# Attention stage of a graph network: sums, gate and n1 feature by node, Newton steps on VectorE

### Which function is being tuned?

```python
h = relu(_ln(x @ W1 + b1, g1, bt1))
row, col = edge_index
h_src = h[row]
ef = concatenate([h_src, h[col]], axis=1)
edge_weights = sigmoid(relu(ef @ We1 + be1) @ We2 + be2)[:, 0]
aggr = segment_sum(edge_weights[:, None] * h_src, col, n)
gate = sigmoid(concatenate([h, aggr], axis=-1) @ Wg + bg)
h_new = gate * aggr + (1.0 - gate) * h          # n1 in the kernel
out = _layernorm(x1 + _ln(h_new, g2, bt2))      # n2 = x1 + the scaled norm of n1
```

### Which lines change?

`change`, the gate, `gated` and n1 are formed feature by node (features on partitions, 512 nodes along the free axis). The product of the sums has its operands exchanged. The factor of the self-loops is written once to a table in DRAM as rows, and for each unit its row of 512 is loaded, broadcast to all 128 partitions (`keep_in`); VectorE multiplies hT by it (`keep`) and subtracts the sums (`differ`). TensorE turns n1 alone, ScalarE copies it out of PSUM. The Newton steps are now VectorE operations, one at a time between its other stages. The buffers of h shrink from 8 to 4 units, and lags change. `sum_slots(pe, out, hot, rows)` is the helper that was there.

```diff
+    per = next(q for q in range(P, 0, -TILES) if units * TILES % q == 0)
+    pieces = units * TILES // per
+    KEEP = keep_rows.rearrange("(u t) s -> u (t s)", t=TILES)
     with ExitStack() as stack:
         m = Memory(nc, stack, "att")
-        h_in = m.sb("h_in", [P, RING, TILES, D])
+        h_in = m.sb("h_in", [P, BATCH, TILES, D])
+        keep_in = m.sb("keep_in", [P, BATCH, UNIT])
...
-        change = m.sb("change", [P, BATCH, TILES, D])
-        changeT, gT = (m.sb(n, [P, 2, UNIT]) for n in ("changeT", "gT"))
-        gated = m.sb("gated", [P, 2, TILES, D])
+        kept, gT, gated, n1T = (m.sb(n, [P, 2, UNIT]) for n in ("kept", "gT", "gated", "n1T"))
+        changeT = m.sb("changeT", [P, BATCH, UNIT])
...
+        rest_rows = m.sb("rest_rows", [per, pieces, P])
...
                 def load(s):
+                    if late(s, BATCH):
+                        sp.wait_ge(edges_turned, s.u - BATCH + 1)
+                    sp.dma_start(h_in[:, s.slot % BATCH], H[s.u]).then_inc(h_loaded[s.slot % BATCH], 16)
+
+                def load_keep(s):
+                    if not late(s, 1):
+                        sp.wait_ge(keep_stored, 16)
+                    if late(s, BATCH):
+                        sp.wait_ge(kept_ready, s.u - BATCH + 1)
+                    sp.dma_start(keep_in[:, s.slot % BATCH], KEEP[bass.ds(s.u, 1), :].to_broadcast([P, UNIT])).then_inc(keep_loaded[s.slot % BATCH], 16)
+
+                def load_hT(s):
                     if late(s, RING):
                         sp.wait_ge(mixed, s.u - RING + 1)
-                        sp.wait_ge(g_product, s.u - RING + 1)
-                    sp.dma_start(h_in[:, s.slot], H[s.u]).then_inc(h_loaded[s.slot], 16)
                     sp.dma_start(hT_in[:, s.slot], hT[:, bass.ds(s.u * UNIT, UNIT)]).then_inc(hT_loaded[s.slot], 16)
...
-                    over_units(sp, units, [(1, load_rel), (2, load), (AHEAD + 11, load_x1), (AHEAD + 22, store)], RING)
+                    over_units(sp, units, [(1, load_rel), (2, load), (4, load_hT), (4, load_keep), (AHEAD + 13, load_x1), (AHEAD + 23, store)], RING)
...
-                def root(j):
-
-
-                    c = j.slot // BATCH
-                    value, product, estimate = small[:, c, 1], guess[:, c, 0], guess[:, c, 1]
-                    pool.wait_ge(guessed, batch(j) + 1)
-                    done = batch(j) * NEWTON
-                    for _ in range(3):
-                        pool.sem_inc(passed, 1)
-                        pool.tensor_tensor(product, value, estimate, ALU.mult).then_inc(newton, 1)
-                        pool.wait_ge(newton, done + 1)
-                        pool.sem_inc(passed, 1)
-                        pool.tensor_tensor(product, product, estimate, ALU.mult).then_inc(newton, 1)
-                        pool.wait_ge(newton, done + 2)
-                        pool.sem_inc(passed, 1)
-                        pool.tensor_scalar(product, product, -0.5, 1.5, ALU.mult, ALU.add).then_inc(newton, 1)
-                        pool.wait_ge(newton, done + 3)
-                        pool.sem_inc(passed, 1)
-                        pool.tensor_tensor(estimate, estimate, product, ALU.mult).then_inc(newton, 1)
-                        done = done + 4
-                        pool.wait_ge(newton, done)
-
                 def scale(s):
                     b = s.slot % 2
                     pool.wait_ge(n1_ready, s.u + 1)
@@ -1807,7 +1800,7 @@
 
                 with pool.If(k["is_regular"]):
                     pool.wait_ge(rows_clear, 1)
-                    over_units(pool, units, [(1, gather), (AHEAD + 8, ends_batch(root), NEXT), (AHEAD + 13, scale)], RING)
+                    over_units(pool, units, [(1, gather), (AHEAD + 15, scale)], RING)
...
-                        pe.wait_ge(change_own, s.u * TILES)
-                    last = sum_slots(pe, sum_ps, weighted[:, b], rows[:, s.slot])
-                    last.then_inc(sum_product, 1)
-
-                def turn_change(s):
-                    pe.wait_ge(change_own, (s.u + 1) * TILES)
-                    if late(s, 1):
                         pe.wait_ge(changeT_ready, s.u)
-                    for t in range(TILES):
-                        last = pe.transpose(change_ps[:, t * P:(t + 1) * P], change[:, s.slot % BATCH, t, :], k["ident"][:])
-                    last.then_inc(change_turned, 1)
+                    sum_slots(pe, sum_ps, rows[:, s.slot], weighted[:, b]).then_inc(sum_product, 1)
 
                 def gates(s):
-                    b = s.slot % 2
                     pe.wait_ge(hT_loaded[s.slot], (s.lap + 1) * 16)
                     if late(s, 1):
                         pe.wait_ge(g_ready, s.u)
                     pe.matmul(g_ps[:], Wg_sum[:], hT_in[:, s.slot], start=True, stop=False)
                     pe.wait_ge(changeT_ready, s.u + 1)
-                    pe.matmul(g_ps[:], Wg_less[:], changeT[:, b], start=False, stop=True).then_inc(g_product, 1)
-
-                def turn_gate(s):
-                    pe.wait_ge(g_ready, s.u + 1)
+                    pe.matmul(g_ps[:], Wg_less[:], changeT[:, s.slot % BATCH], start=False, stop=True).then_inc(g_product, 1)
+
+                def turn_n1(s):
+                    pe.wait_ge(mixed, s.u + 1)
                     if late(s, 1):
-                        pe.wait_ge(multiplied, s.u)
+                        pe.wait_ge(n1_copied, s.u)
                     for t in range(TILES):
-                        last = pe.transpose(g_back[:, t * P:(t + 1) * P], gT[:, s.slot % 2, t * P:(t + 1) * P], k["ident"][:])
-                    last.then_inc(g_turned, 1)
+                        last = pe.transpose(n1_ps[:, t * P:(t + 1) * P], n1T[:, s.slot % 2, t * P:(t + 1) * P], k["ident"][:])
+                    last.then_inc(n1_turned, 1)
 
                 with pe.If(k["is_regular"]):
                     pe.wait_ge(folded, 2)
+                    pe.wait_ge(loops_ready, 1)
+                    for i in range(pieces):
+                        last = pe.transpose(edge_ps[0:per, i // 4, i % 4 * P:(i % 4 + 1) * P], loop_rest[:, i * per:(i + 1) * per], k["ident"][:])
+                    last.then_inc(loops_turned, 1)
+                    pe.wait_ge(rest_ready, 1)
                     over_units(pe, units, delayed(AHEAD, [
-                        (3, dot), (1, turn_edges), (5, gates), (4, turn_change), (3, sum_rows), (1, pairs), (5, turn_gate)]), RING)
+                        (3, dot), (5, gates), (1, turn_edges), (7, turn_n1), (3, sum_rows), (1, pairs)]), RING)
...
-                def copy_change(s):
-                    b = s.slot % 2
-                    act.wait_ge(change_turned, s.u + 1)
-                    if late(s, 2):
-                        act.wait_ge(g_product, s.u - 1)
-                    act.activation(changeT[:, b], change_ps[:], ACT.Copy).then_inc(changeT_ready, 1)
+                def copy_n1(s):
+                    act.wait_ge(n1_turned, s.u + 1)
+                    if late(s, RING):
+                        act.wait_ge(n1_ready, s.u - RING + 1)
+                        act.wait_ge(measured1, s.u - RING + 1)
+                    act.activation(n1[:, s.slot], tiled(n1_ps[:]), ACT.Copy).then_inc(n1_copied, 1)
...
+                    act.wait_ge(loops_turned, 1)
+                    for i in range(pieces):
+                        last = act.activation(rest_rows[:, i, :], edge_ps[0:per, i // 4, i % 4 * P:(i % 4 + 1) * P], ACT.Copy)
+                    last.then_inc(rest_ready, 1)
+                    act.wait_ge(rest_ready, 1)
+                    act.dma_start(keep_rows.rearrange("(b q) s -> q b s", q=per), rest_rows[:]).then_inc(keep_stored, 16)
                     over_units(act, units, delayed(AHEAD, [
-                        (3, weigh), (1, copy_edges), (12, lambda s: apply1(s, 0)), (5, squash), (12, lambda s: apply1(s, 1)),
-                        (4, copy_change), (21, lambda s: apply2(s, 0)), (1, rectify), (21, lambda s: apply2(s, 1))]), RING)
+                        (3, weigh), (5, squash), (1, copy_edges), (14, lambda s: apply1(s, 0)), (7, copy_n1), (14, lambda s: apply1(s, 1)),
+                        (22, lambda s: apply2(s, 0)), (1, rectify), (22, lambda s: apply2(s, 1))]), RING)
+                    act.wait_ge(keep_stored, 16)
 
             @block.vector
             def _(dve):
@@ -1980,34 +1975,38 @@
                                                         weight[:, b, c:c + 1].to_broadcast([P, P]), ALU.is_equal, ALU.mult)
                     last.then_inc(weighted_ready, 1)
 
+                def keep(s):
+
+                    dve.wait_ge(keep_loaded[s.slot % BATCH], (batch(s) + 1) * 16)
+                    dve.wait_ge(hT_loaded[s.slot], (s.lap + 1) * 16)
+                    if late(s, 2):
+                        dve.wait_ge(changeT_ready, s.u - 1)
+                    dve.tensor_tensor(kept[:, s.slot % 2], hT_in[:, s.slot], keep_in[:, s.slot % BATCH], ALU.mult).then_inc(kept_ready, 1)
+
                 def differ(s):
-
```

(86 more changed lines are left out.)

### Where does the old version spend its time?

One profiled execution on the slowest core, in us unless ns is written; L12 is line 12 of the kernel. 1 busy time (PEld: TensorE's weight loads), 2 busy tenths in 40 slices (PEclk: granted clock), 3 DMA queues, 4 the chain that ended last, 5 costly groups with the idle time before them and its releaser, 6 DMA issues. The chain is left out here.

```text
span 4175.1 us, 91764 instructions
## 1 busy us (share of the span) xinstructions
PE 3366.0 (81%) x21387; PEld 2571.8 (62%) x21387; DVE 3099.2 (74%) x9904; ACT 2450.1 (59%) x5003; POOL 2558.7 (61%) x3011
## 2 busy tenths in 40 slices
PE   0011116999999968999999989999999999999993
PEld 0011114777777747888888867766666666676672
DVE  3977775777767768888888827877777778777785
ACT  0035563444444437888888845766676667666676
POOL 3024346777777737777777855766666656566663
PEclk9999999999999989999999989999999999999996
DMA  1047774555555547888888744555555555555552
GB/s 58 1 163 250 263 253 146 152 154 152 153 152 151 151 148 256 300 297 297 298 297 299 275 165 138 173 160 167 158 167 157 168 157 163 159 168 156 166 167 89
DMA packets 434621, 766.51 MB, mean 184 GB/s; under 512 B 64778, under 2 KB 91384, under 8 KB 434316
## 3 DMA queue, kind: packets, MB, share of 16 engines
q1 hardware_dynamic: 395676, 711.00, 50.8%
q0 software_dynamic: 38752, 53.67, 6.3%
HBM read 481.33 MB, written 308.58 MB: 189 GB/s over the span
## 5 line engine op out<-in xcount | busy, mean ns | idle before, releaser
L1075 POOL DMA_INDIRECT conv_rows<-messages,conv_slot_src x588 | 635.6, 1081 | 221.9 <-issue 159.8
L1774 POOL DMA_INDIRECT att_rows<-h,att_slot_src x588 | 645.2, 1097 | 181.1 <-issue 135.3
L1134 ACT ACTIVATE conv_o_out<-conv_o_ps,k_conv_b 128x512 f32<-128x512 f32 x196 | 134.7, 687 | 475.8 <-PE conv_o_ps L1103 475.8
L795 POOL TENSOR_SCALAR msg_y_out<-msg_x_in,msg_inverse,msg_offset 128x128 f32<-128x128 f32 x196 | 162.0, 839 | 378.0 <-DVE msg_offset L757 378.0
L1929 ACT ACTIVATE att_n1n<-att_n,att_small,att_guess 128x128 f32<-128x128 f32 x784 | 339.5, 482 | 41.0 <-POOL att_scaled L1805 41.0
L1942 ACT ACTIVATE att_out_sb<-att_n,att_small,att_guess 128x128 f32<-128x128 f32 x784 | 337.4, 483 | 8.0 <-DVE att_small L2073 8.0
L1024 DVE SCALAR_TENSOR_TENSOR conv_s_in<-conv_y_in,conv_sum_ps 128x512 f32<-128x512 f32 x196 | 134.7, 687 | 241.4 <-DMA conv_y_in<-messages 241.4
L811 PE MATMUL msg_edges<-msg_ones,msg_hot 96*128 96x1 bf16 x588 | 46.9, 172 | 328.4 <-DVE msg_hot L738 328.4
L1392 POOL TENSOR_SCALAR emb_x_out<-emb_mixed,emb_small 128x128 f32<-128x128 f32 x392 | 221.6, 573 | 136.5 <-DVE emb_small L1356 136.5
L1401 POOL TENSOR_TENSOR emb_x_biased<-emb_x_out,k_bt_row 128x512 f32<-128x512 f32 x196 | 248.7, 1269 | 72.0 <-DVE emb_x_out L1365 70.6
L1905 ACT ACTIVATE att_hidden<-att_pre,c_be 128x384 f32<-128x384 f32 x196 | 114.0, 582 | 292.5 <-PE att_pre L1844 292.5
(11 more groups left out here) (216 smaller groups left out, 10755.7 us busy)
## 6 DMA issues: line engine op xcount, KB each, us to landing
msg_x_in<-in_x SPq DMA_DIRECT2D x49, 1024.0 KB
messages<-msg_y_out SPq DMA_DIRECT2D x49, 1024.0 KB, 5.1
conv_y_in<-messages SPq DMA_DIRECT2D x196, 256.0 KB, 3.3
outT<-conv_o_out SPq DMA_DIRECT2D x196, 256.0 KB, 2.1
emb_x_in<-in_x SPq DMA_DIRECT2D x196, 256.0 KB
emb_o_in<-outT SPq DMA_DIRECT2D x196, 256.0 KB, 2.9
x<-emb_x_biased SPq DMA_DIRECT2D x196, 256.0 KB, 2.3
h<-emb_h_out SPq DMA_DIRECT2D x196, 256.0 KB, 2.1
```

What stands on the lines that cost most here:

```text
L1075: pool.indirect_dma_start(out=rows[:, s.slot, t, :], out_offset=None, in_=y, in_offset=bass.IndirectOffsetOnAxis(ap=slot_src[:, s.slot, t: ...
L1774: pool.indirect_dma_start(out=rows[:, s.slot, c, :], out_offset=None, in_=h, in_offset=bass.IndirectOffsetOnAxis(ap=slot_src[:, at:at + 1] ...
```

### How long did it take before?

| | |
|---|---|
| median of 3 runs | 4181.11 us (4170.67 to 4185.8) |
| profiled execution | 4176.87 us, its span 4175.1 us |
| TensorE (PE) busy | 3366.0 us, 81% |
| VectorE (DVE) busy | 3099.2 us, 74% |
| ScalarE (ACT) busy | 2450.1 us, 59% |
| GpSimd (POOL) busy | 2558.7 us, 61% |
| HBM traffic | 189 GB/s over the span |

### Faster or slower?

Change in run time: -6.1%.

The changed kernel takes 3923.53 us (3922.36 to 3926.11, 4 runs) against 4178.64 us (4170.67 to 4185.8) before; the ratio is 0.9391, 95% interval 0.9372 to 0.9409.

The account below looks back on a forecast made before the run. In the attention stage, VectorE's bound was near 1,428 + 70, about 1,500 us, TensorE's 1,400 and its stalls; neither would be reached, so 1,575 us, 100 less than now: kernel 4,080 us, range 3,985 to 4,170.

Parts of the forecast that it names:

- the last 1,675 us: The attention stage, the only place the change acts; TensorE sets the pace there, busy 1,523 us, and stalls when VectorE is late.
- TensorE loses one of its two sets of transposes, 122 us: Attention stage: the gate's turning becomes n1's, taking 122 us off TensorE's 1,523 and leaving about 1,400.
- VectorE gains 49 us of wide operations and 116 us of Newton steps, and rises to 1,428 us: Attention stage: four operations (218 us) become two (267 us); 612 Newton steps come from GpSimd; VectorE becomes as full as TensorE.
- The 183 us of waiting for GpSimd's root go away: Attention stage: VectorE's 183 us of waiting for the root from GpSimd end, in exchange for its added work.
- The 84 us wait for the weights and the unexplained 70 us where the loop comes round stay: Attention stage: two VectorE waits remain, 84 us for weights and 70 us ahead of the change, setting its bound about 1,500.
- Two queues this full will not reach either bound, so 1,575 us: Attention stage: VectorE (about 1,500 us) and TensorE (1,400 and its stalls) exchange weights, sums and n1 in order; 100 less than now.
- The broadcast row: Attention stage loads: 256 KB more for each unit on DMA engines that are half used, claimed to cost nothing.

### Why the forecast had the direction and missed the size

The change was forecast to save 100 us (4,080, range 3,985 to 4,170), and saved 255. The main cause: in the last 1,675 us TensorE was starved by VectorE, which waited for GpSimd's root and stopped at the head of each lap to fetch instructions. The change ended both, the second only by where its code came to lie, so that TensorE runs without gaps at its full clock (a granted clock of 1.00 in 3000 to 3500 us, busy 497.8 of 500), where it had been busy 468.5 at a granted clock of 0.95, falling from 2.4 to 1.2 GHz behind idle stretches such as one of 1.95 us. A lap of 8 units took 68.3 us before; with the Newton steps alone moved to VectorE 59.6, which is TensorE's own work with both sets of transposes; and 56.8 with the whole change. So 8.7 us of the 11.5 were starvation, with the lower clock behind it, and 2.8 were transposes.

- *TensorE loses one of its two sets of transposes, 122 us.* Right in kind, too large: with four more transposes a unit put into the changed kernel it took 3995.3 us instead of 3923.5. They are worth 72 us. The 122 us were the time in which a transpose was under way, 0.60 us for the four of a unit, more at the lower clock. But the next product starts 0.43 us behind the first of them, as in the kernel before:

```profile
3208.18 0.60 PE L1876 MATMUL att_g_back<-c_ident,att_gT 128*128 128x128 f32 x4
3208.61 0.73 PE L1820 MATMUL att_dots<-c_We,att_hidden 128*128 128x1 f32 x6
```

TensorE's busy time fell from 1,523 to 1,353 us all the same: it is 1,432 us with the Newton steps alone moved, so 91 us of the 170 came with the end of the starvation (the granted clock rose from 0.94 to 0.98) and 79 with the rest of the change.

- *VectorE gains 49 us of wide operations and 116 us of Newton steps, and rises to 1,428 us.* The first came as said (266 us for what had taken 218), the Newton steps took 148 us, and yet the total was 1,371 us in the stretch from 2500 us. Other operations became shorter: the three for the weights went from 211 to 170 us, and n1's subtraction from a mean of 865 to 689 ns. And durations of small operations do not add: one Newton step of 0.18 us starts at 2991.28, and the next operation at 2991.39.
- *The 183 us of waiting for GpSimd's root go away.* Right, and worth more than thought. The forecast only took it out of VectorE's idle time. It was also TensorE's starvation: the Newton steps moved alone, on top of the old kernel, gave 3991.5 us, 184 less, though VectorE's load rose.
- *The 84 us wait for the weights and the unexplained 70 us where the loop comes round stay.* This is the step that failed, and it carries most of the miss: both went, and with the stops at the loop's head brought back the changed kernel took 4055.7 us, 24 from the forecast. The first is 3.2 us in the changed kernel, whose VectorE is never ahead of its input; it is no part of TensorE's starvation, since it was 91.3 us in 1,400 where the Newton steps alone were moved, the loop lay well and TensorE was full. The second was instruction fetch. VectorE's loop body of 337 instructions began 120 instructions into a block of 128 and reached into four blocks; each lap fetched five packets of 8,192 bytes, with two stops of 2 to 3 us. In the changed kernel the body is longer, 346, but begins 3 into a block, lies in three, and fetches nothing. That is luck: nothing in the change aimed at it, and the forecast did not see it. With 12 idle instructions put ahead of it the old kernel took 4051.5 us, 124 less; with 64 put ahead the changed kernel took 4055.7, 132 more.
- *Two queues this full will not reach either bound, so 1,575 us.* Wrong for the kernel as it ran, and nearly right for the one that was forecast. The forecast gave VectorE 147 us of idle time, 70 of stops and 77 for such exchanges, on 1,428 us of work. In the changed kernel it had 49 on 1,371: the stretch took 1,420 us, 67 above TensorE's busy time. In the code, VectorE's exchanges with TensorE, but for the weights, lie a unit apart; in 500 us VectorE waited 2.5 us and TensorE was short of 2.2, so Newton steps spread between wide operations hold nothing up. With the stops brought back VectorE was idle 170 us and busy 1,379 in a stretch of 1,548, and the fetches cost 132 us. In the old kernel with the Newton steps moved they cost nothing (3991.5 us with them, 3994.1 without). There VectorE was busy 446 of 500 us. Room alone does not explain it, since the kernel before, with 376 of 500, lost 124 us by them; its waits for the root took the same slack. That is a reading of the waits, and no run separates the two.

The parts don't add. From the 4,175.5 us of the kernel before on the same chip, the fetches alone are worth 124, the Newton steps alone 184, both together 181: where the Newton steps are moved TensorE is already full, and nothing is left for the shift to give. The rest, 71 us from 3994.1 to 3923.5, is what the second set of transposes is worth (72). The whole change in an unlucky place, at 4055.7 us, would have been slower than its Newton steps alone.

The Trainium skill's page "Runtime: NRT & Kernel Launch", section "Instruction fetch mechanics", says that a taken branch whose target has left the instruction window forces a fetch before execution goes on. The stops at the loop's head, 1.76 and 3.15 us in the lap looked at, agree. It gives blocks of 16 KiB (256 instructions). The packets of the queue that stops VectorE measured 8,192 bytes, half of that, and bodies of 337, 346 and 383 instructions ran without fetches where three blocks of 128 held them, and fetched in every lap where they reached into four, so for this engine the measurement decides.

The broadcast row cost nothing that shows: the DMA engines went from a share of 0.51 to 0.72 and the loads of hT landed in 4.7 us instead of 3.0 (medians), and TensorE still has no gaps. No run took the row out alone.

### What carries over to other kernels?

A wait that ends by nothing the profile shows, once a lap at the head of a loop, is worth a look at the instruction queue. If packets come in every lap, count the loop body's instructions and where it starts, and shift it by a few idle ones before judging any other edit: here the shift alone was worth 3%, and it can hide or feign the effect of a change elsewhere in the queue.

A late producer is not priced by its own wait, but by what the engine that sets the pace loses, its clock included. And stalls with different causes that starve the same engine are not to be added: removing one may pay for all.

### What was not expected of the hardware?

- Loop bodies of 301 to 383 instructions on VectorE fetch nothing in the steady state when they lie in three blocks of 128, and 38 to 43 packets in 500 us when they lie in four; all eight kernels here agree, if a block begins where the second stop of the kernel before falls.
- VectorE's operations are held until a GpSimd operation ends: a group of 0.86 us took 2.42, ending 0.17 us behind a scaling of 1.28 us on GpSimd. The Trainium skill's page "SBUF — State Buffer", section "SBUF: two separate sides", has it that the two engines share a pair of ports as an exclusive lock, which a VectorE operation with two SBUF inputs takes against a GpSimd operation that reads SBUF, and that the loser waits for the whole instruction; this trace agrees.
- With the twelve small operations of a batch moved from GpSimd to VectorE in the kernel before, the operations for the weights took 347 ns instead of 406 (3000 to 3500 us), and n1's subtraction 683 instead of 859: VectorE got part of its new load back. In the 500 us before the move seven of either were stretched, each beside a scaling on GpSimd; behind it none were, and in 500 us the scalings ran beside 34 stretched Newton steps instead.
